# A routing stage in which VectorE runs the routing chain alone and GpSimd takes the low parts and the gating of the shared expert's products

## The chip, the cores and the metric

The kernel runs on one core of one Trainium2 chip. The metric is the device time of one execution in microseconds (us); the kernel before takes 2060.32 us as the median of 3 runs, between 2059.29 and 2061.53 us. A core has five engines, each with an instruction queue of its own that is worked off in order: TensorE (PE; its weight loads are shown as PEld), VectorE (DVE), ScalarE (ACT), GpSimd (POOL) and SyncE (SP), which here only issues DMAs. Engines wait for one another by semaphores.

## The reference

The input x has 16 batches of 256 rows by 512 columns, 4096 rows of 512 in all. An attention layer runs over it first. Its 4096 output rows go to a mixture of experts, and the result is added to x:

```python
logits = einsum('bsh,eh->bse', x, gate_w)          # 8 experts
probs = softmax(logits); top_w, top_i = top_k(probs, 2)
top_w = top_w / sum(top_w)
g, u = x @ w_gate[e], x @ w_up[e]                  # 512 -> 352
expert_out = (silu(g) * u) @ w_down[e]             # 352 -> 512
moe_out = sum over the two chosen experts of top_w * expert_out
sh = silu(x @ sw_gate) * (x @ sw_up)               # shared expert, 512 -> 1408
out = x + moe_out + (sh @ sw_down) * sigmoid(x @ shared_gate_w)
```

All is float32. The kernel gets that precision from a faster matmul format by splitting each operand into a high part (a copy rounded to that format, made by ScalarE) and a low part (operand minus high part), and by adding three products: high by high, high by low, low by high.

## The kernel before

Three stages follow one another: attention (to 735 us of the profiled execution), experts (to about 1340 us) and shared. The change is at the start of the experts stage, in the function experts, from 735 to about 852 us. Two things run there side by side.

**The routing chain** turns the logits of all 4096 rows into a list that says which row goes to which of 82 blocks of 128 slots. VectorE does it as a chain of some 65 small operations, each waiting for the one before through the helper link: softmax, the two largest per row (lines 958 to 967), the ranks within each expert (two matmuls of TensorE, rank, line 1070), the tile bounds of each expert (bounds_done, line 1001), and each row's slot (lines 1008 to 1015). Then 16 rounds build the list (hot_ones, lines 1025 and 1027): a round has two one-hot tables, token_at (4 times 82 columns) and is_row (4 times 128 columns). VectorE makes both by comparing, GpSimd multiplies token_at by the row's number (times_token, line 801), and TensorE multiplies the two tables (place_tokens, line 1076, 4 matmuls a round). Only after the last round is the list ready (ids_done). GpSimd then gathers the first tile's 256 rows (gather, lines 823 and 826) and TensorE turns them (turn, line 1121).

**The products ahead.** To keep TensorE busy meanwhile, the shared expert's gate and up products for the first 512 rows are computed here. After four turns of the rows (up_turn, line 1083) come SI = 11 steps t, each with 128 of the 1408 columns. A step has:
- load_up(t) on SP (line 739): two DMAs of 256 KB into one of two raw buffers;
- up_high(t) on ScalarE (line 861): the high part of the weights;
- up_low(t) on GpSimd (line 808): the low part. In the trace the two buffers of high and low parts are called e_hi_g and e_lo_g for even t, e_hi_u and e_lo_u for odd t, as they borrow the experts' buffers;
- up(t, 0) and up(t, 1) on TensorE (line 1089): 12 matmuls of 128x512 each for gate and up;
- silu(t) on ScalarE (line 872);
- up_h(t) on VectorE (line 946): silu times the up product, read from PSUM, into a_h;
- the store of a_h to DRAM (held, line 755).

The order of all of it is written out by hand, engine by engine. VectorE has its up_x_low (line 939, low parts of the turned rows) and its 11 up_h at fixed places within the chain. The rounds lie in the steps t = FIRST to FIRST+3, four in each, two after the gate product and two after the up product. TensorE waits for the low weights of step t (a_wlo), and before an up product for the up_h of two steps earlier. GpSimd has nothing but up_low and times_token until the list is ready. The order on SP is this:

```python
load_up(0); load_up(1); load(0)
# 9 DMAs of 512 KB: zeros into the tail of routed
for t in range(SI):
    if t + 2 < SI:
        sp.wait_ge(a_wlo, t + 1)
        load_up(t + 2)
    sp.wait_ge(a_h_done, t + 1)
    # store of a_h(t)
sp.wait_ge(lo_done, NPARTS)
load(1)
```

Here load(e) brings expert e's weights, 704 + 704 + 512 + 192 KB (lines 733 to 735). Their high parts are made by ScalarE (split, line 846), their low parts by VectorE (split, line 911). Before its first tile each expert's block of work has the split of the next expert ahead of it, on ScalarE and on VectorE, so the first tile of expert 0 waits on VectorE for the split of expert 1, and so for load(1). The tile's products are at lines 1138 (up) and 1150 (down).

## Time and profile before

| | us |
|---|---|
| median of 3 runs | 2060.32 |
| profiled execution, own time | 2059.99 |
| its span | 2058.2 |
| experts' first operations | 735.5 |
| first product ahead (line 1089) starts | 749.97 |
| last product ahead starts | 832.24 |
| first tile's down products (line 1150) start | 852.00 |

The span is the time from the first to the last instruction that the profiler saw; the execution's own time lies 1.8 us above it. Over the whole kernel TensorE is busy in 93% of the span, VectorE in 53%, ScalarE in 34% and GpSimd in 30%. Rows of the timeline give start, duration, engine, line, operation and, in brackets, how long the engine had been idle before and what released it. Matmuls overlap, so the distance between two starts says more than the duration of one.

### The profile page before, as it was taken

To read this page: it belongs to the slowest core of one execution; us is meant where nothing else is said; L and a number is where in the kernel's file an instruction comes from. 1 tells how busy PE (TensorE), PEld (TensorE's weight loads), DVE (VectorE), ACT (ScalarE), POOL (GpSimd) and SP (SyncE) were. 2 spreads that over 40 slices of the span, in tenths; PEclk is the share of its full clock that TensorE was granted. 3 is DMA by queue.
4 is the path that set the end of the run, shared out by engine and by line. 5 is a ranking of instruction groups with operands and counts; after the bars stand their busy time and mean duration, and the time that the engine had idled before them with its cause. 6 is when DMAs were issued, how large, how long until landed. Compare 5 with 4: busy or idle time off the path is not lost. (4 is left out here: it accounts for less than half of the span.)

```text
span 2058.2 us, 30150 instructions
## 1 busy us (share of the span) xinstructions
PE 1922.2 (93%) x10324; PEld 1416.7 (69%) x10325; DVE 1082.7 (53%) x1723; ACT 709.4 (34%) x1276; POOL 620.0 (30%) x444
## 2 busy tenths in 40 slices
PE   4999999999999869899999999979999999999995
PEld 2444444444444347799999999868888888888874
DVE  3788878887888548443444433343423323242334
ACT  1566666666666623232333332231010101011000
POOL 3556566666665526211111111100101001010101
PEclk6899999999999969999999999989999999999998
DMA  7776767676765063422333232162302112130204
GB/s 125 111 115 100 111 96 130 101 108 98 128 90 73 21 226 97 150 91 100 124 124 111 83 115 82 67 182 73 102 21 82 41 61 66 36 102 0 93 26 143
DMA packets 117831, 195.83 MB, mean 95 GB/s; under 512 B 11264, under 2 KB 43008, under 8 KB 117776
## 3 DMA queue, kind: packets, MB, share of 16 engines
q1 hardware_dynamic: 106736, 158.94, 34.4%
q0 software_dynamic: 11040, 36.18, 6.1%
q8 instruction: 31, 0.51, 0.1%
q14 instruction: 24, 0.20, 0.0%
HBM read 100.68 MB, written 43.25 MB: 70 GB/s over the span
## 5 line engine op out<-in xcount | busy, mean ns | idle before, releaser
L420 DVE TENSOR_REDUCE maxcol<-ps_m 128x1 f32<-128x512 f32 x512 | 336.9, 681 | 138.5 <-PE ps_m L562 133.4
L337 ACT ACTIVATE e<-ps_e 128x512 f32<-128x512 f32 x512 | 297.3, 596 | 186.5 <-PE ps_e L557 185.7
L148 POOL TENSOR_TENSOR e<-e 128x2048 f32<-128x2048 f32 x64 | 225.6, 3524 | 179.0 <-ACT e L337 178.9
L1384 DVE TENSOR_TENSOR s_h_f<-s_silu,s_ps_u 128x512 f32<-128x512 f32 x77 | 52.9, 688 | 393.5 <-PE s_ps_u L1456 344.0
L562 PE MATMUL ps_m<-kside,qside 97*128 97x512 f32 x512 | 224.3, 443 | 34.7 <-DVE maxcol L420 19.1
L1326 POOL DMA_INDIRECT s_chosen<-routed,s_slot_now x64 | 61.6, 962 | 620.9 <-DVE s_total L1430 609.6
L557 PE MATMUL ps_e<-qside,kside 98*128 98x512 f32 x512 | 236.8, 465 | 3.3 <-ACT e L337 2.1
L557 PEld LDWEIGHTS ps_e<-qside,kside 98*128 98x128 f32 x512 | 96.8, 190 | 191.8 <-ACT e L337 158.7
L1352 ACT ACTIVATE s_silu<-s_ps_g 128x512 f32<-128x512 f32 x77 | 46.0, 598 | 528.8 <-PE s_ps_g L1456 521.3
L1053 DVE TENSOR_TENSOR e_h_f<-e_silu,e_ps_h 128x256 f32<-128x256 f32 (+1 forms) x108 | 45.2, 418 | 250.1 <-ACT e_silu L894 250.1
L562 PEld LDWEIGHTS ps_m<-kside,qside 97*128 97x128 f32 x512 | 101.1, 197 | 80.6 <-DVE maxcol L420 54.6
L1467 PE MATMUL s_ps_y<-s_d_hi,s_h_hi 128*128 128x512 f32 x352 | 140.0, 398 | 10.2 <-DVE s_h_lo L1404 10.2
L1467 PE MATMUL s_ps_y<-s_d_lo,s_h_hi 128*128 128x512 f32 x352 | 138.7, 394 | 0.0
L1467 PE MATMUL s_ps_y<-s_d_hi,s_h_lo 128*128 128x512 f32 x352 | 138.7, 394 | 0.0
L455 PE MATMUL ps_num<-e,v 128*32 128x512 f32 x1024 | 138.0, 611 | 0.1
L386 DVE RECIPROCAL den<-den 128x128 f32<-128x128 f32 x128 | 119.5, 940 | 15.4 <-ACT den L268 15.4
L1456 PE MATMUL s_ps_g<-s_x_hi,s_gu_hi 128*128 128x512 f32 x308 | 121.3, 394 | 3.7 <-DVE s_d_lo L1373 3.6
L1138 PE MATMUL e_ps_h<-e_x_hi,e_hi_g 128*128 128x256 f32 (+1 forms) x432 | 122.0, 282 | 1.7 <-DVE e_x_lo L917 1.7
L1138 PE MATMUL e_ps_h<-e_x_lo,e_hi_u 128*128 128x256 f32 (+1 forms) x432 | 121.9, 282 | 0.0
L1138 PE MATMUL e_ps_h<-e_x_lo,e_hi_g 128*128 128x256 f32 (+1 forms) x432 | 121.9, 282 | 0.0
L1138 PE MATMUL e_ps_h<-e_x_hi,e_lo_g 128*128 128x256 f32 (+1 forms) x432 | 121.8, 282 | 0.0
L1138 PE MATMUL e_ps_h<-e_x_hi,e_hi_u 128*128 128x256 f32 (+1 forms) x432 | 121.6, 281 | 0.0
(233 smaller groups left out, 4189.0 us busy)
## 6 DMA issues: line engine op xcount, KB each, us to landing
routed<-e_y SPq DMA_DIRECT2D x36, 512.0 KB, 2.8
kside<-q_hi SPq DMA_DIRECT2D x64, 256.0 KB
qside<-qm_hi SPq DMA_DIRECT2D x64, 256.0 KB
x_f<-in_x SPq DMA_DIRECT2D x16, 512.0 KB, 3.5
kside<-q_lo SPq DMA_DIRECT2D x32, 256.0 KB
qside<-qm_lo SPq DMA_DIRECT2D x32, 256.0 KB
attn<-xo SPq DMA_DIRECT2D x32, 256.0 KB, 3.4
keep_rows<-attn SPq DMA_DIRECT2D x8, 1024.0 KB, 5.6
```

Of the source, the lines that this page charges most:

```text
L148: eng.tensor_tensor(into, into, e[k + 1][:, heads, :], ALU.add).then_inc(done, 1)
L337: act.activation(e[kb][:, g, :], ps_e[g % 2][:, :], ACT.Exp, scale=SCALE).then_inc(e_done, 1)
L386: dve.reciprocal(den[par][:, c], den[par][:, c]).then_inc(rd_done, 1)
L420: dve.reduce_max(maxcol[par][:, g * KB + kb:g * KB + kb + 1], ps_m[g % 2][:, :], AX.X).then_inc(max_done, 1)
L455: last = nc.tensor.matmul(ps_num[g * DK:(g + 1) * DK, :], v[n % RING][:, kb, g, :], e[kb][:, g, :], start=(kb == 0), stop=(kb == KB - 1))
L557: nc.tensor.matmul(ps_e[g % 2][:, :], kside[n][:, g, cols], qside[n][:, g, :], start=True, stop=True).then_inc(e_mm, 1)
L562: nc.tensor.matmul(ps_m[g % 2][:, :], qside[s2][0:MAXROW, g, cols], kside[s2][0:MAXROW, g, :], start=True, stop=True).then_inc(m_mm, 1)
L1138: last = nc.tensor.matmul(ps_h[t][0:width, k, :], l[k][:, m, at:at + width], r[:, m, :], start=(c == 0), stop=(c == len(terms) - 1))
L1326: pool.indirect_dma_start(out=chosen[k][s % 2][:], out_offset=None, in_=routed, in_offset=bass.IndirectOffsetOnAxis(ap=slot_now[:, k, s:s ...
L1384: dve.tensor_tensor(h_f[:], silu[:], ps_u[:], ALU.mult).then_inc(h_done, 1)
L1456: last = nc.tensor.matmul(ps[:], l[:, t, k, m, :], r[:, m, :], start=(c == 0), stop=(c == len(terms) - 1))
L1467: last = nc.tensor.matmul(ps_y[s][:], l[t % 2][:, c], r[:, t, :], start=(t == 0 and m == 0), stop=(t == NI - 1 and m == 2))
```

## The change

It does the following, all within experts.

- GpSimd computes the low parts of the turned rows (x_low_ahead) and all 11 up_h. As GpSimd is given SBUF tensors only, ScalarE makes a plain copy of each turned row block (a_x_f) beside the high part, and a plain copy of each up product (a_u).
- GpSimd's order is: x_low_ahead, up_low(0), up_low(1), then for t = 0 to 9 up_low(t + 2) and up_h(t); then the first gather; then up_h(10).
- VectorE has neither. It makes token_at with four tensor_scalar operations of 82 columns a round, which compare and multiply at once; times_token is gone.
- The rounds lie in steps 5 to 8 (FIRST = 5).
- On SP load(0) is issued at step 4 of the loop, ahead of load_up(6), and the 9 DMAs of zeros after load(1).
- TensorE turns the first tile's rows between the gate and the up product of step 10, and ScalarE makes their high part ahead of the copy of that up product. TensorE's waits are for ScalarE's copies (a_xf, a_u_done) where they were for the subtractions and up_h.

The diff; left out are declarations of semaphores, and the old place of turn, whose lines are the same as at its new one:

```diff
@@ -652,21 +652,23 @@
+    a_x_f = sb("a_x_f", [P, HT, GT], f32)
...
+    a_u = [sb(f"a_u{n}", [P, GT], f32) for n in range(2)]
...
-    a_ps_u = [ps_h[2][:].rearrange("p k s -> p (k s)"), ps_y[0][:]]
+    a_ps_u = [ps_y[n][:] for n in range(2)]
@@ -717,7 +719,8 @@
-    FIRST = 6
+    FIRST = 5
+    LOAD_FIRST = 4
@@ -741,12 +744,9 @@
         load_up(1)
-        load(0)
...
-        sp.wait_ge(consts, 8)
-        for j in range(FEWEST, NTILES):
-            sp.dma_start(routed[j * ST:(j + 1) * ST, :].rearrange("(s p) h -> p s h", p=P), zeros[:]).then_inc(filled, 16)
         for t in range(SI):
+            if t == LOAD_FIRST:
+                load(0)
...
                 sp.wait_ge(a_wlo, t + 1)
@@ -755,6 +755,9 @@
         sp.wait_ge(lo_done, NPARTS)
         load(1)
+        sp.wait_ge(consts, 8)
+        for j in range(FEWEST, NTILES):
+            sp.dma_start(routed[j * ST:(j + 1) * ST, :].rearrange("(s p) h -> p s h", p=P), zeros[:]).then_inc(filled, 16)
...
         sp.wait_ge(bounds_done, 1)
@@ -794,11 +797,11 @@
-        def times_token(m, n):
...
-            pool.wait_ge(col_hot, m + 1)
-            of = token[:].rearrange("p k b -> p (k b)")[:, RO * m:RO * (m + 1)]
-            pool.tensor_tensor(token_at[n][:], token_at[n][:], each(of, NCOL), ALU.mult).then_inc(token_hot, 1)
+        def x_low_ahead():
+            for m in range(HT):
+                pool.wait_ge(a_xf, m + 1)
+                pool.wait_ge(a_xhi, m + 1)
+                pool.tensor_tensor(a_x_lo[:, m, :], a_x_f[:, m, :], a_x_hi[:, m, :], ALU.subtract).then_inc(a_xlo, 1)
...
         def up_low(t):
@@ -807,15 +810,20 @@
-        for t in range(FIRST + 1):
-            up_low(t)
-        for t in range(FIRST, SI):
-            for m in rounds_after(t, 0):
-                times_token(m, m % 2)
-            if t + 1 < SI:
-                up_low(t + 1)
-            for m in rounds_after(t, 1):
-                times_token(m, m % 2)
+        def up_h(t):
+            pool.wait_ge(a_silu_done, t + 1)
+            pool.wait_ge(a_u_done, t + 1)
+            if t >= 2:
+                pool.wait_ge(a_stored[t % 2], 16 * (t // 2))
+            pool.tensor_tensor(a_h[t % 2][:], a_silu[t % 2][:], a_u[t % 2][:], ALU.mult).then_inc(a_h_done, 1)
...
+        x_low_ahead()
+        up_low(0)
+        up_low(1)
+        for t in range(SI - 1):
+            if t + 2 < SI:
+                up_low(t + 2)
+            up_h(t)
         pool.wait_ge(bounds_done, 1)
@@ -827,6 +835,7 @@
         gather(0)
+        up_h(SI - 1)
@@ -863,6 +872,7 @@
         for m in range(HT):
...
+            act.activation(a_x_f[:, m, :], a_ps_t[m % 2], ACT.Copy).then_inc(a_xf, 1)
         up_high(0)
...
         for t in range(SI):
@@ -870,15 +880,18 @@
+            if t == SI - 1:
+                x_high(0)
+            act.wait_ge(a_u_mm, t + 1)
+            act.activation(a_u[t % 2][:], a_ps_u[t % 2], ACT.Copy).then_inc(a_u_done, 1)
...
                 up_high(t + 2)
             if t == SI - 3:
                 split(0, 0)
...
+        act.wait_ge(a_u_done, SI)
...
-        act.wait_ge(a_u_mm, SI)
-        x_high(0)
         act.wait_ge(bounds_done, 1)
@@ -933,18 +946,6 @@
-        def up_x_low():
-            for m in range(HT):
-                dve.wait_ge(a_xhi, m + 1)
-                dve.tensor_tensor(a_x_lo[:, m, :], a_ps_t[m % 2], a_x_hi[:, m, :], ALU.subtract).then_inc(a_xlo, 1)
...
-        def up_h(t):
-            dve.wait_ge(a_silu_done, t + 1)
-            dve.wait_ge(a_u_mm, t + 1)
-            if t >= 2:
-                dve.wait_ge(a_stored[t % 2], 16 * (t // 2))
-            dve.tensor_tensor(a_h[t % 2][:], a_silu[t % 2][:], a_ps_u[t % 2], ALU.mult).then_inc(a_h_done, 1)
@@ -952,7 +953,6 @@
-        up_x_low()
@@ -966,7 +966,6 @@
-                up_h(0)
@@ -976,7 +975,6 @@
-        up_h(1)
@@ -987,7 +985,6 @@
-        up_h(2)
@@ -999,7 +996,6 @@
         dve.tensor_copy(keep["bounds"][:], bounds_f[:]).then_inc(bounds_done, 1)
-        up_h(3)
@@ -1013,32 +1009,27 @@
-            if k == 0:
-                up_h(4)
...
         def hot_ones(m, n):
...
-            of = slice(RO * m, RO * (m + 1))
-            dve.tensor_tensor(token_at[n][:], same(iota_c[:], NCOL), each(slot_col[:].rearrange("p k b -> p (k b)")[:, of], NCOL),
-                              ALU.is_equal).then_inc(col_hot, 1)
-            dve.tensor_tensor(is_row[n][:], same(iota_r[:], P), each(slot_row[:].rearrange("p k b -> p (k b)")[:, of], P),
+            cols, of = slot_col[:].rearrange("p k b -> p (k b)"), token[:].rearrange("p k b -> p (k b)")
+            for c in range(RO):
+                a = RO * m + c
+                dve.tensor_scalar(token_at[n][:, c, :], iota_c[:], cols[:, a:a + 1], of[:, a:a + 1],
+                                  ALU.is_equal, ALU.mult).then_inc(token_hot, 1)
+            dve.tensor_tensor(is_row[n][:], same(iota_r[:], P), each(slot_row[:].rearrange("p k b -> p (k b)")[:, RO * m:RO * (m + 1)], P),
...
-        for t in range(FIRST, SI):
-            for m in rounds_after(t, 0):
-                hot_ones(m, m % 2)
-            up_h(t - 1)
-            for m in rounds_after(t, 1):
-                hot_ones(m, m % 2)
-            if t == FIRST + 3:
-                dve.wait_ge(id_mm, TOPK * NBLK)
-                dve.tensor_copy(token_of[:], ps_id).then_inc(ids_done, 1)
+        for m in range(ROUNDS):
+            hot_ones(m, m % 2)
+        dve.wait_ge(id_mm, TOPK * NBLK)
+        dve.tensor_copy(token_of[:], ps_id).then_inc(ids_done, 1)
         split(0, 0)
-        up_h(SI - 1)
...
+        dve.wait_ge(a_silu_done, SI)
@@ -1071,14 +1062,14 @@
         def place_tokens(m, n):
...
-            pe.wait_ge(token_hot, m + 1)
+            pe.wait_ge(token_hot, RO * (m + 1))
...
         def up_turn(m):
...
-                pe.wait_ge(a_xlo, m - 1)
+                pe.wait_ge(a_xf, m - 1)
@@ -1088,6 +1079,15 @@
+        def turn(j):
+            pe.wait_ge(rows_in, 16 * SB * (j + 1))
+            for a in range(2):
+                for m in range(HT // 2):
+                    k = a * HT // 2 + m
+                    for s in range(SB):
+                        last = nc.tensor.transpose(ps_t[a][:, m, s * P:(s + 1) * P], rows[:, s, k * P:(k + 1) * P], ident[:])
+                last.then_inc(t_mm, 1)
...
         for m in range(HT):
@@ -1102,8 +1102,10 @@
+            if t == SI - 1:
+                turn(0)
...
-                pe.wait_ge(a_h_done, t - 1)
+                pe.wait_ge(a_u_done, t - 1)
             up(t, 1, a_ps_u[t % 2], a_u_mm)
@@ -1111,18 +1113,6 @@
         pe.wait_ge(bounds_done, 1)
...
...
...
-        turn(0)
-        pe.wait_ge(a_h_done, SI)
```

## Rows read from the trace of the kernel before

**Rows 1.** First line of the page.
```profile
span 2058.2 us, 30150 instructions
```
**Rows 2.** Waits from 735 to 850 us: total, times, longest.
```profile
PE e_ps_h L1089 <- POOL e_lo_g L808: 8.0, 2, 4.2
```
**Rows 3.** Windows: length, busy time of PE, PEld, DVE, ACT, POOL; granted clock, DMA share, GB/s.
```profile
768.16:771.90 3.74, 3.74 (x10) 2.94 (x11) 3.53 (x7) 0.00 (x0) 2.33 (x1) 0.56 0.58 175
771.90:794.50 22.60, 22.60 (x100) 18.56 (x99) 18.62 (x42) 6.64 (x8) 8.70 (x5) 1.00 0.34 105
...
838.00:844.00 6.00, 6.00 (x44) 6.00 (x43) 0.00 (x0) 0.00 (x0) 0.70 (x1) 0.81 0.95 309
852.00:857.20 5.20, 5.20 (x12) 4.12 (x13) 3.16 (x8) 0.00 (x0) 0.25 (x1) 0.50 0.99 344
```
**Rows 4.** Timeline of VectorE in the stage.
```profile
747.54 2.57 DVE L959 TENSOR_TENSOR e_eq<-e_prob,e_m 128x256 f32<-128x256 f32 x1
...
759.20 0.43 DVE L959 TENSOR_TENSOR e_eq<-e_rest,e_m 128x256 f32<-128x256 f32 x1
...
794.59 0.67 DVE L946 TENSOR_TENSOR e_a_h<-e_a_silu,e_ps_y 128x512 f32<-128x512 f32 x1
...
803.05 0.67 DVE L946 TENSOR_TENSOR e_a_h<-e_a_silu,e_ps_h 128x512 f32<-128x512 f32 x1
...
811.61 0.67 DVE L946 TENSOR_TENSOR e_a_h<-e_a_silu,e_ps_y 128x512 f32<-128x512 f32 x1
```
**Rows 5.** Timeline of ScalarE in the stage.
```profile
742.40 0.60 ACT L865 ACTIVATE e_a_x_hi<-e_ps_t 128x512 fp32r<-128x512 f32 x1 [2.79 <-PE e_ps_t L1083]
...
755.30 0.60 ACT L872 ACTIVATE e_a_silu<-e_ps_h 128x512 f32<-128x512 f32 x1 [5.66 <-PE e_ps_h L1089]
764.63 1.06 ACT L861 ACTIVATE e_hi_g<-keep_raw_gu 128x1024 fp32r<-128x1024 f32 x1 [8.73 <-DMA keep_raw_gu<-in_sw_up]
...
800.91 1.06 ACT L861 ACTIVATE e_hi_g<-keep_raw_gu 128x1024 fp32r<-128x1024 f32 x1 [5.53 <-DMA keep_raw_gu<-in_sw_up]
...
807.99 1.06 ACT L861 ACTIVATE e_hi_u<-keep_raw_gu 128x1024 fp32r<-128x1024 f32 x1 [3.15 <-DMA keep_raw_gu<-in_sw_up]
...
817.27 1.06 ACT L861 ACTIVATE e_hi_g<-keep_raw_gu 128x1024 fp32r<-128x1024 f32 x1 [3.87 <-DMA keep_raw_gu<-in_sw_up]
...
820.78 1.56 ACT L846 ACTIVATE e_hi_d<-e_raw_d 128x1024 fp32r<-128x1024 f32 x2
...
844.44 1.38 ACT L846 ACTIVATE e_hi_g<-e_raw_g 128x1408 fp32r<-128x1408 f32 x1 [8.35 <-DMA e_raw_d<-in_w_down]
```
**Rows 6.** Timeline of GpSimd in the stage.
```profile
747.48 2.35 POOL L808 TENSOR_TENSOR e_lo_g<-keep_raw_gu,e_hi_g 128x1024 fp32r<-128x1024 f32 x1 [9.38 <-ACT e_hi_g L861]
...
765.76 2.35 POOL L808 TENSOR_TENSOR e_lo_g<-keep_raw_gu,e_hi_g 128x1024 fp32r<-128x1024 f32 x1 [13.42 <-ACT e_hi_g L861]
...
827.48 0.18 POOL L823 COPY e_now<-e_token_of 128x2 uint32<-128x2 uint32 x1 [1.18 <-DVE e_token_of L1038]
```
**Rows 7.** Groups of GpSimd by line and shape over the span: busy, mean ns.
```profile
L232 POOL TENSOR_TENSOR c_lo<-c_f,c_hi 128x512 fp32r<-128x512 f32 x32 | 41.4, 1294 | 42.1 <-ACT c_hi L275 42.1
```
**Rows 8.** Timeline of SP in the stage (issues only).
```profile
743.58 9.71 SPq L748 DMA_DIRECT2D routed<-e_zeros  x9
...
833.81 0.44 SPq L733 DMA_DIRECT2D e_raw_g<-in_w_gate  x1
```
**Rows 9.** Timeline of TensorE at the stage's end.
```profile
804.04 0.98 PE L1076 MATMUL e_ps_r<-e_token_at,e_is_row 128*128 128x82 f32 x8
...
826.88 0.48 PE L1089 MATMUL e_ps_h<-e_a_x_hi,e_hi_g 128*128 128x512 f32 x1
...
832.24 0.40 PE L1089 MATMUL e_ps_h<-e_a_x_hi,e_lo_g 128*128 128x512 f32 x1
834.24 1.10 PE L1121 MATMUL e_ps_t<-e_ident,e_rows 128*128 128x128 f32 x8 [1.60 <-DMA e_rows<-attn,e_now]
...
852.00 0.79 PE L1150 MATMUL e_ps_y<-e_hi_d,e_h_hi 128*128 128x512 f32 x1 [3.85 <-DVE e_h_lo L1057]
```

More of the change, by code:

```diff
@@ L660, in experts @@
     a_ps_g = [ps_h[n][:].rearrange("p k s -> p (k s)") for n in range(2)]
-    a_ps_u = [ps_h[2][:].rearrange("p k s -> p (k s)"), ps_y[0][:]]
+    a_ps_u = [ps_y[n][:] for n in range(2)]
     a_rows_in, a_raw_in, a_stored = sem("a_rows_in"), [sem(f"a_raw_in{n}") for n in range(2)], [sem(f"a_stored{n}") for n in range(2)]
     a_t_mm, a_g_mm, a_u_mm = sem("a_t_mm"), sem("a_g_mm"), sem("a_u_mm")
-    a_xhi, a_xlo, a_whi, a_wlo = sem("a_xhi"), sem("a_xlo"), sem("a_whi"), sem("a_wlo")
-    a_silu_done, a_h_done = sem("a_silu_done"), sem("a_h_done")
+    a_xf, a_xhi, a_xlo, a_whi, a_wlo = sem("a_xf"), sem("a_xhi"), sem("a_xlo"), sem("a_whi"), sem("a_wlo")
+    a_silu_done, a_u_done, a_h_done = sem("a_silu_done"), sem("a_u_done"), sem("a_h_done")
     chain, shifted, expd, both, ranked, copied, bounds_done = (sem(n) for n in (
         "chain", "shifted", "expd", "both", "ranked", "copied", "bounds_done"))
-    row_hot, col_hot, token_hot, id_mm, ids_done = (sem(n) for n in ("row_hot", "col_hot", "token_hot", "id_mm", "ids_done"))
+    row_hot, token_hot, id_mm, ids_done = (sem(n) for n in ("row_hot", "token_hot", "id_mm", "ids_done"))
     base, consts, raw_in = sem("base"), sem("consts"), sem("raw_in")
@@ L1113, in _ @@
         pe.sem_inc(y_mm, SB)
-        def turn(j):
-            pe.wait_ge(rows_in, 16 * SB * (j + 1))
-            for a in range(2):
-                for m in range(HT // 2):
-                    k = a * HT // 2 + m
-                    for s in range(SB):
-                        last = nc.tensor.transpose(ps_t[a][:, m, s * P:(s + 1) * P], rows[:, s, k * P:(k + 1) * P], ident[:])
-                last.then_inc(t_mm, 1)
-        turn(0)
-        pe.wait_ge(a_h_done, SI)
         def start(e, n, first):
```

## The prediction

> **What bounds the kernel now.** I started from the page's first line, which gives the sum its base: the span is 2058.2 us [rows 1], the execution's own time 2059.99, so 1.8 us lie around it. The change touches 735 to 852 us only, so everything is counted there, and from one fixed point: the start of the first tile's down products, 852.00 [rows 9]. What comes after it is the same code on the same data, and I carry it over whole.
>
> The timelines say who sets the pace. In the windows TensorE takes 22.60 us for 100 matmuls at a granted clock of 1.00, 0.226 us each, with no idle [rows 3]; a step of 24 is 5.4 us. That holds for steps 3 to 6. From step 7 on the routing rounds pace the steps: two up_h lie 8.56 us apart (803.05 and 811.61) [rows 4]. Before that the stage loses time once: step 2's weights reach ScalarE only at 764.63, after 8.73 us of idle [rows 5], because their load was issued behind 9.71 us of zero DMAs [rows 8]; TensorE waits up to 4.2 us for the low part [rows 2] and restarts at a clock of 0.56 over 3.74 us [rows 3]. At the end TensorE finishes the last product at 832.64 [rows 9], but the down products wait for VectorE, which splits expert 1's weights first: load(1) is issued at 833.81 [rows 8] and its data frees ScalarE at 844.44 [rows 5], 10.6 us later. From there to 852.00 are 7.6 us [rows 5, 9]. So each microsecond by which load(1) is issued later moves the whole rest of the kernel.
>
> **The start of the stage.** ScalarE's copies begin at 742.40 [rows 5]; two of at most 0.60 us have to be done before GpSimd can subtract the first block, 743.6. GpSimd needs 1.29 us for two inputs of 128x512 [rows 7], four of them 5.2, and 2.35 for up_low(0) [rows 6]: 751.1, where it was 747.48 + 2.35 = 749.83. So 1.3 us later. The gate product of step 0 took until 755.30 [rows 5], about 5.4 us at the low clock, so now to 756.5, and the up product (12 x 0.226 = 2.7) to 759.2. Moving load(0) and the zeros away brings step 2's weights in time: the load is issued at 751.1 and the slowest such wait below is 5.65 us. The idle and the slow restart before step 2 go, a gain of some 4 us at that point.
>
> **A closed loop that was open before.** This step decides. SP is in order: it issues load_up(t+3) only after the store of a_h(t), so after up_h(t). Before, up_h(t) was VectorE's and needed nothing but the products of step t. Now it stands on GpSimd behind up_low(t+2), which needs ScalarE's up_high(t+2), which needs the data of load_up(t+2). So each load is issued only after the previous load's data has arrived, been rounded, subtracted, and after one more multiply. One turn is:
> - from the end of up_h to ScalarE on fresh weights, through store, two issues and landing: 803.72 to 807.99 = 4.27 us, 812.28 to 817.27 = 4.99, 795.26 to 800.91 = 5.65 [rows 4, 5]. I take 4.6, between the two short ones, as GpSimd is not in a long operation then;
> - ScalarE's up_high until GpSimd starts, 764.63 to 765.76 = 1.13 [rows 5, 6];
> - up_low 2.35 [rows 6]; up_h on GpSimd 1.29 [rows 7] for 0.67 on VectorE [rows 4].
>
> Sum 9.4 us a step, with ends 9.0 and 10.4. TensorE's own 5.4 us lie inside it; so do the rounds, 4 x 4 matmuls a step at 0.98 / 8 = 0.12 us each [rows 9], together 7.4 in steps 5 to 8, and even the restart at the low clock (some 2 us) mostly. The chain of VectorE is finished sooner without its up_h, but nobody waits for that: the list was and is needed at the rounds, and their pace is now the loop's.
>
> The loop starts with up_h(0). It ends 0.6 (copy a_u) + 1.13 + 2.35 + 1.29 = 5.4 us after 759.2, at 764.6. up_low(3) is ready at 764.6 + 4.6 + 1.13 + 2.35 = 772.7; TensorE could have begun step 3 at about 771 (steps 1 and 2 and the rank products). Seven turns to step 10 are 65.8 us.
>
> **load(0) inside the loop.** It is issued ahead of load_up(6), and the queue is worked off in order. load(0) and load_up(6) are 2112 + 512 KB, just the bytes of load(1) with the 512 KB gather beside it, which took 10.6 us (833.81 to 844.44) at 309 GB/s [rows 3, 5, 8]. With the store before it 11.0 instead of 4.6: 6.4 us more, with ends 4 (if load_up slips past part of it) and 8. Step 10's gate product thus starts at X = 772.7 + 65.8 + 6.4 = 844.9; before it was 826.88 [rows 9]. That is 18.0 later.
>
> **The end of the stage.** ScalarE went from up_high(10) at 817.27 to the end of split(0, 0) at 822.34, 5.1 us [rows 5]. up_high(10) starts at X - 3.5, so it is free at X + 1.6; silu(9) and the copy a_u(9), 0.6 each, end at X + 2.8 and up_h(9) at X + 4.1. The gather stands behind it. From its first copy to TensorE's turn are 834.24 - 827.48 = 6.76 us [rows 6, 9]: turn at X + 10.9, where TensorE has been idle since X + 2.7. The turn takes 1.1 us at full clock [rows 9] and 2.0 at half, the last up product 2.7, or 5.2 at the 0.43 us a matmul that the window at clock 0.50 shows [rows 3]; I take 4.1, as the clock comes back on the way. It ends at E = X + 16.7; before, it was X + 5.8. Then a_u 0.6, up_h(10) 1.3, store 0.4, so load(1) goes out at E + 2.4, where it was 833.81 - 832.64 = 1.2. With 10.6 and 7.6 us as before the down products start at E + 20.6 = X + 37.3 = 882.2. The early turn and x_high(0) win nothing, as load(1) ends the wait. The zeros come behind load(1) in the same queue: 4.7 MB, some 15 us, done before the first tile's result is stored, and load(2) behind them has four more tiles' time; I count nothing, and up to 5 us if they slow load(1).
>
> 882.2 - 852.0 = +30.2. 2059.99 + 30.2 = 2090.2; the median lies 0.3 above the profiled execution, so 2090.5.
>
> Where a VectorE operation with two SBUF inputs meets GpSimd's subtraction, the trace shows the one behind it held up: e_eq takes 2.57 us beside the up_low of 747.48 and 0.43 alone [rows 4, 6]. The Trainium skill's page SBUF — State Buffer, section "Who interferes with whom", has the rule for it: the pair of ports is locked for a whole instruction, and whoever comes second waits fully. That speaks against the change, because GpSimd is now on the critical loop and VectorE isn't: if GpSimd is the second each time, two operations a step in steps 5 to 8 wait out up to 0.67 us each and two up_h at the end up to 1.6 us of split, at most 8 us more, 2098. The 2.35 us taken above contain one such meeting, so by the row I add nothing.
>
> **Rivals.**
> - *The loop does not govern, TensorE stays the bound.* It would need load_up(t+3) to go out before the data of t+2 is used up; against it stand the order of the two queues and the 4.27 us at least from up_h to data. Step 2 at 764.6 + 1, eight steps of 5.4 and 64 round matmuls (7.8): X = 816.7; up_h(9) at X + 2.1, turn at X + 8.9, E = X + 14.1, down products at 851.4: -0.6, so 2059.7. Not slower. It decides if a turn costs less than 5.4 us. 6%.
> - *TensorE stays at 1.2 GHz*, since it idles 4 of 9.4 us in each step. For: 0.50 in the 5.2 us after the 3.85 us idle at 852 [rows 3, 9]. Against: after 4.2 us of idle the low clock lasted 3.74 us and then it was 1.00 for 22.6 [rows 3]. A step would be 24 x 0.43 = 10.4 us, rounds 15 us more in all; 72.8 + 15 replace 65.8 + 6.4 and X comes 15.6 later: 2106. 7%. The Trainium skill, TensorE: Matmul & The Clock Gate, section "HAM oscillation", tells of a kernel whose bursts between DMA waits start at the low clock every time.
> - *The DMAs collide*: zeros slow load(1) and its gather, or load(0) costs 8: +5 to +7, 2096. 10%.
> - *Every term at its low end*: 9.0 a turn (-2.8), load(0) 4 (-2.4), the end of the stage at full clock (-2.4): 2083. 12%.
>
> **How the numbers follow.** The forecast has 65%. The range 2078 to 2104 takes in the low and the colliding case with a few us for sizes between the ends. 0.2% is 4 us, about what a measurement can tell: faster 3% and same 4% come from the first rival and a part I have not seen; slower 93%.
>
> **What would show it.** In the trace after: up_low and up_h back to back on GpSimd, then idle released by ScalarE for about 5.5 us a step, ScalarE released by the weights' DMA; TensorE idle ahead of the gate product in steps 3 to 10, about 16 us between up_low(5) and up_low(6), 9.4 else; 8 us idle before the turn; load(1) issued near 864; down products near 882. Wrong if TensorE runs steps 3 to 10 at 5.4 us with no idle, or if the step is much longer than 10.4.

## The result, and the profile after

The kernel after takes 2091.32 us (median of 4 runs, 2089.87 to 2091.89), the kernel before 2060.12 (2059.29 to 2061.53). The ratio is 1.0148, with a 95% interval of 1.0132 to 1.0163: 1.5% slower. The forecast was 2090.5, in a range of 2078 to 2104. The profiled execution took 2090.99, in which the span is 2089.2 [rows 1 for before].

From the start of the first tile's down products on, the kernel takes 1206.2 us before and 1205.4 after. What comes ahead of the stage differs by 0.6 (t0 below). So the 31 us lie between t0 and the first down product, a stretch that takes 116.5 us before and 147.7 after.

First the waits of the stage, by engine (waiting instruction, what released it, total us, times, longest), of the kernel after:

```profile
POOL e_lo_g L811 <- ACT e_hi_g L870: 37.6, 5, 13.4
ACT e_hi_g L870 <- DMA keep_raw_gu<-in_sw_up: 29.7, 4, 13.7
ACT e_hi_u L870 <- DMA keep_raw_gu<-in_sw_up: 22.7, 4, 7.2
...
PE e_ps_h L1080 <- POOL e_lo_g L811: 18.6, 3, 9.4
...
PE e_ps_t L1089 <- DMA e_rows<-attn,e_now: 12.3, 2, 7.9
```

Read against the data flow: TensorE waits for GpSimd's low part, GpSimd for ScalarE's high part, ScalarE for the weights' DMA. TensorE's wait for the low part, the fourth of these rows, stood at 8.0 us before [rows 2]. What the DMA waits for is not in this view; the queues show it. GpSimd's timeline of the kernel after (start, duration, idle before and what ended it); the kernel before's is in [rows 6]:

```profile
789.78 2.38 POOL L811 TENSOR_TENSOR e_lo_u<-keep_raw_gu,e_hi_u 128x1024 fp32r<-128x1024 f32 x1 [5.62 <-ACT e_hi_u L870]
792.12 1.28 POOL L818 TENSOR_TENSOR e_a_h<-e_a_silu,e_a_u 128x512 f32<-128x512 f32 x1
806.80 2.34 POOL L811 TENSOR_TENSOR e_lo_g<-keep_raw_gu,e_hi_g 128x1024 fp32r<-128x1024 f32 x1 [13.40 <-ACT e_hi_g L870]
809.10 1.27 POOL L818 TENSOR_TENSOR e_a_h<-e_a_silu,e_a_u 128x512 f32<-128x512 f32 x1
815.85 2.38 POOL L811 TENSOR_TENSOR e_lo_u<-keep_raw_gu,e_hi_u 128x1024 fp32r<-128x1024 f32 x1 [5.48 <-ACT e_hi_u L870]
818.19 1.26 POOL L818 TENSOR_TENSOR e_a_h<-e_a_silu,e_a_u 128x512 f32<-128x512 f32 x1
...
843.28 2.42 POOL L811 TENSOR_TENSOR e_lo_g<-keep_raw_gu,e_hi_g 128x1024 fp32r<-128x1024 f32 x1 [5.58 <-ACT e_hi_g L870]
845.65 5.29 POOL L818 TENSOR_TENSOR e_a_h<-e_a_silu,e_a_u 128x512 f32<-128x512 f32 x2
850.88 1.17 POOL L831 COPY e_now<-e_token_of 128x2 uint32<-128x2 uint32 x1
```

SP's queue (issues only; before: [rows 8]):

```profile
793.43 0.34 SPq L755 DMA_DIRECT2D held<-e_a_h  x1
793.81 0.43 SPq L736 DMA_DIRECT2D e_raw_g<-in_w_gate  x1
...
796.81 0.53 SPq L742 DMA_DIRECT2D keep_raw_gu<-in_sw_up  x1
810.40 0.34 SPq L755 DMA_DIRECT2D held<-e_a_h  x1
...
865.01 0.43 SPq L736 DMA_DIRECT2D e_raw_g<-in_w_gate  x1
...
867.64 10.76 SPq L760 DMA_DIRECT2D routed<-e_zeros  x9
```

ScalarE (before: [rows 5]):

```profile
805.66 1.06 ACT L870 ACTIVATE e_hi_g<-keep_raw_gu 128x1024 fp32r<-128x1024 f32 x1 [13.72 <-DMA keep_raw_gu<-in_sw_up]
...
814.71 1.06 ACT L870 ACTIVATE e_hi_u<-keep_raw_gu 128x1024 fp32r<-128x1024 f32 x1 [7.01 <-DMA keep_raw_gu<-in_sw_up]
...
862.60 0.60 ACT L886 ACTIVATE e_a_u<-e_ps_y 128x512 f32<-128x512 f32 x1 [2.58 <-PE e_ps_y L1080]
876.23 1.38 ACT L855 ACTIVATE e_hi_g<-e_raw_g 128x1408 fp32r<-128x1408 f32 x1 [13.04 <-DMA e_raw_d<-in_w_down]
```

Put side by side, the three views close a ring. up_h on GpSimd ends at 810.37 (809.10 + 1.27); SP issues its store 0.03 later and then the next weights; ScalarE has them at 814.71; GpSimd subtracts at 815.85 and multiplies at 818.19, to 819.45. The next turn starts there. Each engine in the ring is idle for more than half of it. The turns, from one end of up_h to the next, are 9.35, 9.04, 9.24, then 16.97 with load(0) in it, then 9.08, 9.11 and 9.14.

TensorE (before: [rows 9]), and three windows (before: [rows 3]; length, busy time of PE, PEld, DVE, ACT, POOL; granted clock, DMA share, GB/s):

```profile
782.99 0.79 PE L1080 MATMUL e_ps_h<-e_a_x_hi,e_hi_g 128*128 128x512 f32 x1 [3.29 <-POOL e_lo_g L811]
...
809.19 0.79 PE L1080 MATMUL e_ps_h<-e_a_x_hi,e_hi_g 128*128 128x512 f32 x1 [9.43 <-POOL e_lo_g L811]
...
820.40 0.64 PE L1067 MATMUL e_ps_r<-e_token_at,e_is_row 128*128 128x82 f32 x4 [2.68 <-DVE e_is_row L1023]
...
857.41 1.97 PE L1089 MATMUL e_ps_t<-e_ident,e_rows 128*128 128x128 f32 x8 [7.89 <-DMA e_rows<-attn,e_now]
...
883.79 0.79 PE L1140 MATMUL e_ps_y<-e_hi_d,e_h_hi 128*128 128x512 f32 x1 [6.29 <-DVE e_h_lo L1048]
```
```profile
799.80:809.20 9.40, 0.01 (x1) 0.01 (x1) 2.71 (x9) 2.03 (x3) 2.40 (x2) 0.62 0.44 121
809.20:818.00 8.80, 8.51 (x36) 6.99 (x36) 3.90 (x7) 2.14 (x3) 3.32 (x2) 0.82 0.29 89
818.00:843.00 25.00, 18.12 (x93) 14.81 (x94) 20.86 (x45) 5.25 (x7) 8.77 (x6) 1.00 0.31 95
```

In steps 3 to 6 and ahead of the turn TensorE is idle where the forecast put it: it waits 1.61, 3.29, 0.90 and 9.43 us for the low part of steps 3 to 6, and 7.89 us for the gathered rows. After 3.29 and after 9.43 us it restarts at the lower of its two levels (matmuls 0.43 us apart until 788.3 and until about 812) and is then back at 1.00. In steps 7 to 10 the forecast had it idle ahead of the gate product too, and there it is not. In the third window, which holds the gate products of steps 7 to 9, TensorE is idle for 6.9 of 25 us, in five gaps of 0.9 to 2.7 us, and none of them is released by the low part: all five end with VectorE's is_row, as the row at 820.40 does. In these steps TensorE would otherwise wait for the ring; something that the forecast did not price has filled that wait, and at step 10 a little more than filled it. It is VectorE (before: [rows 4]):

```profile
815.04 0.68 DVE L1023 TENSOR_TENSOR e_is_row<-e_iota_r,e_slot_row 128x512 fp32r<-128x512 f32 x1
815.64 4.10 DVE L1021 TENSOR_SCALAR e_token_at<-e_iota_c,e_slot_col,e_token 128x82 fp32r<-128x82 f32 x4
...
820.27 1.01 DVE L1021 TENSOR_SCALAR e_token_at<-e_iota_c,e_slot_col,e_token 128x82 fp32r<-128x82 f32 x4
```

Four one-hots take 1.01 us alone and 4.10 us when they start together with GpSimd's pair, up_low from 815.85 and up_h to 819.45; the second of them took 2.42 us, just as long as up_low beside it, and the third 1.30, as long as up_h, where the other two took 0.31 each. So each of GpSimd's two instructions holds up one one-hot. TensorE's 2.68 us of idle at 820.40 follow from it. In this kernel the ring hides all but some 0.9 us of it (the start of step 10, below), and e1 and e2 lay it open.

### The profile page after: what moved, and what is told of

The parts are those of the page before. It is cut to its first block and busy times, and to the rows that moved or that the text cites. A ratio compares the mean times of both kernels' runs of the same rounds, so it can differ in the third digit from the quotient of the medians.

```text
span 2089.2 us, 30198 instructions
## 1 busy us (share of the span) xinstructions
PE 1926.3 (92%) x10324; PEld 1419.7 (68%) x10325; DVE 1082.5 (52%) x1756; ACT 716.5 (34%) x1291; POOL 624.9 (30%) x443
## 5 line engine op out<-in xcount | busy, mean ns | idle before, releaser
L1128 PE MATMUL e_ps_h<-e_x_lo,e_hi_u 128*128 128x256 f32 (+1 forms) x432 | 121.8, 282 | 0.0
```

The costliest lines, as they stand in the source:

```text
L1128: last = nc.tensor.matmul(ps_h[t][0:width, k, :], l[k][:, m, at:at + width], r[:, m, :], start=(c == 0), stop=(c == len(terms) - 1))
```

## The experiments

Each kernel is read at the same points of its profiled execution, counted from t0, the stage's first GpSimd instruction: the list of rows is ready, load(1) is issued, the first down product starts. What follows "down" is 1203.5 to 1206.5 us in all of them. Profiles give single executions; the medians decide. The runs of e5, e7, e8, e10, e11 and e12 spread over 8 to 13 us, those of after, e1, e2, e3, e6 and e9 over 2 to 5. Each ratio is against the kernel before on the same chip, whose medians were 2060.1 to 2060.7.

| kernel | median us | ratio to before, 95% | list | load(1) | down |
|---|---|---|---|---|---|
| before | 2060.1 | | 91.6 | 98.3 | 116.5 |
| after | 2091.3 | 1.0132 to 1.0163 | 105.0 | 128.9 | 147.7 |
| e1 GpSimd: up_h(t) ahead of up_low(t+2) | 2077.2 | 1.0064 to 1.0098 | 92.1 | 114.5 | 133.0 |
| e2 SP: store one step later | 2082.0 | 1.0084 to 1.0124 | 95.6 | 118.5 | 137.5 |
| e3 load(0) at its old place | 2083.9 | 1.0094 to 1.0128 | 97.5 | 121.8 | 140.6 |
| e4 before, zeros behind load(1) | 2057.0 | 0.9967 to 0.9987 | 88.5 | 95.2 | 112.4 |
| e5 = e1 + e3 | 2082.8 | 1.0072 to 1.0114 | 99.2 | 121.6 | 140.7 |
| e6 load(1) before the last stores | 2088.6 | 1.0113 to 1.0147 | 104.5 | 115.9 | 144.5 |
| e7 up_h back on VectorE | 2068.7 | 1.0024 to 1.0048 | 92.3 | 105.6 | 124.3 |
| e8 = e7 + x_low on VectorE + load(0) early | 2066.5 | 1.0018 to 1.0043 | 89.0 | 104.8 | 123.8 |
| e9 after, turn(0) behind the last up product | 2079.1 | 1.0066 to 1.0100 | 105.5 | 121.6 | 138.6 |
| e10 = e8 + e9 | 2066.6 | 1.0005 to 1.0034 | 92.1 | 104.6 | 122.2 |
| e11 = e5, rounds from step 6 | 2081.9 | 1.0063 to 1.0125 | 102.6 | 120.6 | 139.6 |
| e12 = e10, rounds from step 6 | 2062.0 | 0.9992 to 1.0021 | 94.3 | 101.0 | 119.6 |

**e1 and e2: open the ring, once at GpSimd, once at SP.** Both leave every instruction in place and only exchange two neighbours in one queue.

```
e1, GpSimd's loop:          e2, SP's loop:
+   up_h(t)                     load_up(t + 2)
    up_low(t + 2)           -   store a_h(t)
-   up_h(t)                 +   store a_h(t - 1)
```

> The kernel after, with one swap on GpSimd: up_h(t) stands ahead of up_low(t+2) instead of behind it. Same operations, same engines. The closed-loop theory: the load for step t+3 now needs only up_h(t), so it goes out about 2 us after the products of step t and its low part is ready 10 us after them, just as TensorE comes to it. TensorE's idle ahead of the gate product in steps 3, 4, 5, 7 goes (6 us and the slow restarts), step 6 keeps a wait of about 5 us for load(0); the rounds may hold steps 5 to 8 at 8 to 9 us. The last gate product starts 10 to 20 us earlier, total 2071 to 2081 us. Rival (the cost is in the operations themselves: GpSimd's multiply of 1.3 us for 0.7, and operations of VectorE and GpSimd that shut each other out): nothing of that changes, total 2088 to 2093.

> The kernel after, with one change on SyncE: the store of a_h(t) is issued after the load for step t+3 instead of before it, so the load no longer waits for up_h(t). GpSimd's order is as it was. The closed-loop theory: cut at this other point the loop is open too; loads come about a step earlier, the same 10 to 20 us are won, total 2071 to 2081. If it matters on GpSimd only that up_low is in time ahead of up_h (an order theory), this one stays at 2088 to 2093.

e1 brought 14.1 us (stage 14.7), e2 9.3 (stage 10.2), which leaves e2 1 us above the range expected of both. In e1 the ring is gone: before the rounds GpSimd's up_h follow at 5.5 and 6.4 us (760.90, 766.39, 772.75, 778.25, 783.74), and its idle ahead of them ends with TensorE's product or ScalarE's copy of it. Only step 6's up_low still waits 6.79 us, for the weights queued behind load(0). So the closed ring is real, and it is the two queue orders that close it. But the medians stay 17 and 21 us above before's on the same chip (2060.7), where a stage without the ring should be level with it. In the steps with rounds e1 shows what stands behind (its VectorE, then GpSimd, ScalarE and TensorE):

```profile
807.04 4.11 DVE L1021 TENSOR_SCALAR e_token_at<-e_iota_c,e_slot_col,e_token 128x82 fp32r<-128x82 f32 x4 [0.87 <-PE e_ps_r L1067]
811.08 0.68 DVE L1023 TENSOR_TENSOR e_is_row<-e_iota_r,e_slot_row 128x512 fp32r<-128x512 f32 x1
...
817.23 4.12 DVE L1021 TENSOR_SCALAR e_token_at<-e_iota_c,e_slot_col,e_token 128x82 fp32r<-128x82 f32 x4 [0.87 <-PE e_ps_r L1067]
```
```profile
807.39 1.35 POOL L818 TENSOR_TENSOR e_a_h<-e_a_silu,e_a_u 128x512 f32<-128x512 f32 x1 [6.50 <-PE e_ps_y L1080]
808.70 2.38 POOL L811 TENSOR_TENSOR e_lo_g<-keep_raw_gu,e_hi_g 128x1024 fp32r<-128x1024 f32 x1
...
817.58 1.35 POOL L818 TENSOR_TENSOR e_a_h<-e_a_silu,e_a_u 128x512 f32<-128x512 f32 x1 [6.49 <-PE e_ps_y L1080]
```
```profile
811.81 0.64 PE L1067 MATMUL e_ps_r<-e_token_at,e_is_row 128*128 128x82 f32 x4 [1.52 <-DVE e_is_row L1023]
```

Every 10.2 us the same picture: TensorE frees a buffer, VectorE starts on the next one-hots and in the same moment GpSimd takes up_h and up_low, 1.35 + 2.38. The one-hots take 4.11 us instead of 1.01 and TensorE waits for them. The weights are there (ScalarE needed no DMA in these steps). Before, a step with rounds took 8.56 [rows 4]. This is a second limit, close behind the first. e1 also keeps the early turn and its wait, 5.81 us here.

**e3: load(0) back ahead of the loop.** One line moved: load(0) directly after load_up(1).

> The kernel after, with load(0) back at the start, behind load_up(1), instead of inside the loop at step 4. The turn with load(0) in it took 16.97 us in the trace after where its neighbours take 9.1, so the theory of load(0) inside the closed loop expects 7.9 us less, total 2083 to 2084, and all turns 9.1. Rival (load(0) is hidden, the rounds would have held that step anyway): less than 3 us won, 2088 to 2091.

2083.9, as the ring theory has it: no turn of 17 us is left (up_h(0) to up_h(8) start 9.1 to 9.5 us apart), and 7.4 us of the median go, 7.1 in the stage.

**e4: the kernel before with only its zeros moved** behind load(1).

```
         load_up(1)
         load(0)
-        nine DMAs of zeros
         loop: load_up(t + 2), store a_h(t)
         load(1)
+        nine DMAs of zeros
```

> The kernel before, with only the 9 zero DMAs moved behind load(1); load(0) stays at the start, VectorE keeps its up_h. It tells what this part of the change is worth alone. Theory: step 2's weights arrive in time, so 4.2 us of idle and about 1.6 us of slow restart go; total 2054 to 2056 against 2060. Rival (the zeros cost at their new place as much as at the old, by slowing load(1) or the gathered rows): no difference, 2059 to 2062.

2057.0, 0.1 to 0.3% below before: the only kernel here that beats it, and 1 us above the range expected. The high part of step 2 is ScalarE's at 756.76, where before it waited 8.73 us for the DMA until 764.63 [rows 5]:

```profile
756.76 1.06 ACT L861 ACTIVATE e_hi_g<-keep_raw_gu 128x1024 fp32r<-128x1024 f32 x1 [2.21 <-PE e_ps_h L1089]
```

At "down" this is 4.1 us, at the median 3 to 4. The zeros cost nothing visible at their new place: load(1)'s data arrives 9.6 us after its issue (830.01 to 839.60), not later than before's 10.6 [rows 5, 8].

**e5 and e11: the two repairs together, then the rounds one step later.** e5 is e1 with load(0) early; e11 sets FIRST from 5 to 6 in it.

> The kernel of e1_pool_order (2077.2 us) with load(0) back at the start as well. In e1 the steps with rounds are 10.2 us long though the weights come in time: VectorE's operations for the rounds wait out GpSimd's 3.7 us of up_h and up_low in each step. Theory that this lock is the second limit right behind the loop: load(0) matters only until the first round (TensorE waits 4.0 us there for VectorE, not for weights), so 0 to 3 us are won, total 2074 to 2077, and the steps with rounds stay at 10.2. If loads still set the pace, the 7.4 us of e3 come again: 2070.

> The kernel of e5 (GpSimd's order swapped, load(0) at the start, 2082.8 us) with the rounds in steps 6 to 9 as before the change. e5 was no faster than e1 though its weights come in time: TensorE reached the first round 5.9 us before VectorE's chain was through, and two of the next steps ran at a granted clock of 0.74 and 0.86, 13.1 and 11.8 us long instead of 10.2. Theory: with one more step of products ahead of the rounds that idle is filled and the clock stays, 8 to 10 us won, 2073 to 2075. If the rounds are slow for their own sake (lock only), the step merely changes sides, 0 to 3 us, 2080 to 2083.

Both missed: 2082.8 and 2081.9, 5 us above e1 alone. With the weights in time TensorE arrives early at the first round and stands for the routing chain, 6.01 us, against 4.03 in e1:

```profile
793.48 1.05 PE L1066 MATMUL e_ps_r<-e_token_at,e_is_row 128*128 128x82 f32 x4 [6.01 <-DVE e_is_row L1022]
```

After it e5 goes on at a mixed clock. The same window in e1 and then in e5 (columns as in [rows 3]):

```profile
805.00:815.00 10.00, 7.58 (x41) 6.15 (x40) 9.13 (x21) 2.14 (x3) 3.70 (x2) 1.00 0.27 79
```
```profile
805.00:815.00 10.00, 8.08 (x30) 6.76 (x31) 6.24 (x20) 1.23 (x3) 0.64 (x2) 0.66 0.17 50
```

The steps of e5 take 13.1, 11.8 and 10.2 us, those of e1 10.2 each. e11 was to remove the idle and did so only in part: 3.68 us are left, clocks of 0.66 to 0.84 follow, and the steps are 13.1 and 11.8 again. So in these profiles what arrives earlier is lost to the longer idle and to a lower clock. Both profiles are of slower executions of their kernels (2085.8 in a spread of 2077.6 to 2086.2 for e5, 2085.9 in 2075.4 to 2088.1 for e11), so how far the clock alone explains the medians is not shown. Why e1 came back to 1.00 after 4.03 us of idle and e11 did not after 3.68 stays open.

**e6: load(1) out before the last store.** SP issues it as soon as expert 0 is split, ahead of its wait for a_h(10).

> The kernel after, with load(1) issued before the last store's wait, as soon as VectorE has split expert 0's weights (852.6 in the trace after) instead of after up_h(10) (865.0); the zeros stay behind the store. Theory that load(1) ends the wait for the first down products (883.8): it lands 12 us earlier, TensorE's 6.3 us of idle there go, and the next limit is its own tile 0 and turn(1): 8 us won less what the gathered rows lose beside load(1), total 2082 to 2086. Rival (the early turn and the gather set the end): no change, 2089 to 2092.

13 us earlier at the issue, 3.2 at "down", 2.7 at the median. That misses the range by 2.6 us and lies nearer to the rival, no change. The next waits took over, both for gathered rows:

```profile
858.96 1.97 PE L1090 MATMUL e_ps_t<-e_ident,e_rows 128*128 128x128 f32 x8 [9.67 <-DMA e_rows<-attn,e_now]
878.13 1.97 PE L1090 MATMUL e_ps_t<-e_ident,e_rows 128*128 128x128 f32 x8 [5.05 <-DMA e_rows<-attn,e_now]
```

The first wait was 7.89 in after. From the gather's first copy to this turn it takes 9.57 us (849.39 to 858.96) where after takes 6.53 (850.88 to 857.41), with load(1) issued between, at 851.15; that load(1) slows it is likely, and not shown alone. The second turn ends its wait later too (878.13 against 875.53), in a stage that starts 0.8 earlier, though load(1) has landed by then. The down products follow it without idle. load(1)'s late issue is thus not by itself the price of the end of the stage.

**e7 and e8: the operations back one after the other.** e7 gives up_h back to VectorE, reading PSUM; the copies a_u go with it. e8 also gives x_low back and moves load(0) up. The fused one-hots, FIRST = 5, the place of the zeros and the early turn stay.

> The kernel after, with up_h back on VectorE at its old places (reading PSUM, no copy a_u on ScalarE); the rest of the change stays. Closed-loop theory: the load no longer stands behind up_low, as in e1, and GpSimd has 1.3 us a step less with which it can shut VectorE out: e1's gain of 14 us and some 1.3 us in each of four steps with rounds, less 0.7 of up_h on VectorE, and load(1) 1 us earlier: 2070 to 2076, steps with rounds 8.5 to 9.7 us. If GpSimd's order alone counts and not its load, it equals e1, 2077.

> e7, with the low parts of the turned rows back on VectorE too and load(0) back at the start: what is left of the change are the zeros behind load(1), the fused compare and multiply on VectorE, rounds from step 5 and the early turn. Theory: each part that lengthened the critical path is gone, so it is near the kernel before with late zeros (2057), 1 to 4 us less or more as four narrow tensor_scalar a round are shorter (1.54 us a round) than the ping-pong with GpSimd: 2053 to 2062. If the early turn or the narrow operations cost more than thought, 2063 to 2070.

e7 returns 22.7 of the 31.2 us, the largest single part by far and more than the 15 to 21 expected: the ring, of which e1 alone gave 14.1 back, and with it the longer lock. With up_low alone on GpSimd the one-hots that it meets take 3.1 us, not 4.1. e8 adds 2 us and stays at 2066.5, above the 2053 to 2062 of its theory and inside its rival's range.

**e9 and e10: turn(0) and x_high(0) behind the last up product**, in after and in e8.

```
 TensorE, step 10:   gate products
-                    turn(0)
                     up products
+                    turn(0)
```

> The kernel after, with the first tile's turn and its high part back at their old place, behind the last up product; all else as changed. Theory that load(1) sets the end and that the early turn delays it: the last up product no longer waits behind the turn (TensorE idle 7.9 us ahead of it in the trace after), up_h(10) is then held only by the gather in GpSimd's queue, its store and load(1) go out about 8 us earlier (865.0 to 857), so do the down products: total 2082 to 2085. Rival (the turn is hidden work won, as its place suggests): 2 to 4 us slower, 2093 to 2095.

> The kernel of e8 (up_h and x_low on VectorE, load(0) at the start, 2066.5 us), with the turn back behind the last up product. In the traces e8 has the list of rows as early as e4 (89.0 and 88.5 us after the stage's start) but needs 34.8 us instead of 23.9 from there to the down products. Theory that this is the early turn: 8 to 11 us won, 2055 to 2059, even with e4 (2057), so the fused one-hot operations and the earlier rounds are worth nothing. Rival (rounds from step 5, which leave two steps behind them, cost it): under 3 us won, 2064 to 2067.

In after the early turn costs 12.3 us at the median and 9.1 in the stage, 3 us more than the expected range allows; in e8 nothing at the median and 1.6 in the stage. The expectation for e10, 2055 to 2059, fell. The difference is where the list stands. In after the gather is queued on GpSimd behind up_h(8) and up_h(9), which VectorE's split blocks (5.29 us for two), and TensorE's last up product, a_h(10) and load(1) all stand behind the turn that waits for it. In e8 the list is there 16 us earlier, and TensorE waits only 2.49 us ahead of its turn, not 7.89. In e9 load(1) goes out 7.4 us earlier than in after:

```profile
858.65 1.97 PE L1088 MATMUL e_ps_t<-e_ident,e_rows 128*128 128x128 f32 x8 [6.07 <-DMA e_rows<-attn,e_now]
...
874.68 0.49 PE L1138 MATMUL e_ps_y<-e_hi_d,e_h_hi 128*128 128x512 f32 x1 [0.75 <-DVE e_h_lo L1047]
```

The turn itself is 1.2 us later than in after, the down products 9.1 earlier: they wait 0.75 us where after waits 6.29.

**e12: e10 with the rounds at steps 6 to 9 again.** up_h(4) goes back between the two parts of the slot numbers, as before. Against e4 it then differs in who makes the one-hots (VectorE alone, fused, instead of VectorE and GpSimd in turn) and, with that, in where GpSimd's up_low stands. Two leftovers of the change were not tried alone: the up product's PSUM buffers, and a wait of ScalarE that is gone ahead of x_high(0).

```
-    FIRST = 5
+    FIRST = 6
```

> e10 with the rounds at steps 6 to 9 instead of 5 to 8, and up_h(4) between the two parts of the slot numbers, as the kernel before has them; the one-hots stay fused on VectorE. In e10 the list is ready at t0 + 92.1 and load(1) goes out at t0 + 104.6, 12.5 us later, because the two steps 9 and 10 stand behind the rounds; with the rounds from step 6 only one does, as in before, where it is 6.7. Theory (the place of the rounds is what is left of the loss): load(1) 6.7 to 7.5 us behind the list, the list 0 to 2 us later (TensorE no longer idles 2.3 us ahead of the first round), so load(1) at t0 + 99 to 101 and down at t0 + 117 to 119; median 2060 to 2063, level with before and some 4 us above e4. Rival (the fused one-hots on VectorE, locked out for 3.1 us a step by GpSimd's subtraction, are what is left): the list comes about 5 us later than in e10, load(1) stays near t0 + 104 and the median at 2066.

2062.0, level with before; list, load(1) and median as expected to within 0.1, "down" 0.6 above it. One step less stands behind the list (load(1) 6.7 us after it, 12.4 in e10). What is left against e4, 5.8 us at load(1), is put down to the fused form. Its rounds, VectorE of e12:

```profile
813.70 0.67 DVE L931 TENSOR_TENSOR e_a_h<-e_a_silu,e_ps_y 128x512 f32<-128x512 f32 x1
...
819.30 1.02 DVE L1014 TENSOR_SCALAR e_token_at<-e_iota_c,e_slot_col,e_token 128x82 fp32r<-128x82 f32 x4 [1.86 <-PE e_ps_r L1066]
820.23 0.69 DVE L1016 TENSOR_TENSOR e_is_row<-e_iota_r,e_slot_row 128x512 fp32r<-128x512 f32 x1
820.84 3.10 DVE L1014 TENSOR_SCALAR e_token_at<-e_iota_c,e_slot_col,e_token 128x82 fp32r<-128x82 f32 x4
...
824.46 0.67 DVE L931 TENSOR_TENSOR e_a_h<-e_a_silu,e_ps_y 128x512 f32<-128x512 f32 x1
```

From up_h to up_h a step is 10.76 us (813.70 to 824.46); in e4 it is 8.5 to 9.4. In each step GpSimd's up_low meets the last of the four groups of one-hots between two up_h (3.10 us, the others 1.0). In e4 GpSimd's own multiply stands between, and in two of the four steps up_low then runs while VectorE waits for TensorE (GpSimd, then VectorE, of e4):

```profile
798.70 2.36 POOL L808 TENSOR_TENSOR e_lo_g<-keep_raw_gu,e_hi_g 128x1024 fp32r<-128x1024 f32 x1
...
801.22 0.50 DVE L1025 TENSOR_TENSOR e_token_at<-e_iota_c,e_slot_col 128x328 fp32r<-128x328 f32 x1 [2.48 <-PE e_ps_r L1076]
```

In the other two an operation of VectorE is held here as well (is_row 2.88 us at 790.61, token_at 2.26 at 808.61).

**The sum.** Read at "down", one change after the other: after 147.7; up_h back to VectorE -23.4 (e7); x_low and load(0) -0.6 (e8); turn -1.6 (e10); rounds from step 6 -2.6 (e12); one-hots shared again -7.2 (e4); zeros at their old place +4.1 (before), 116.5. Each step is the difference of two single profiles, and such an execution lies up to 4.5 us from its kernel's median (e4's: 2052.5 and 2057.0), so the small steps are not told from zero; the order matters too, as the turn's 1.6 here and 9.1 in e9 show. By medians the same row is -22.7, -2.2, +0.1, -4.6, -5.0 and +3.2.

## Why the prediction was right

**The ring.** It was forecast at 9.4 us a turn, in a range of 9.0 to 10.4; six turns without load(0) took 9.04 to 9.35, mean 9.16. Its terms: up_h to ScalarE 4.6, measured 4.3 to 4.6; ScalarE to GpSimd 1.13, measured 1.14; up_low 2.35, measured 2.34 to 2.46; up_h 1.29, measured 1.26 to 1.30. e1 and e2 show that it is the cause. What was wrong is how far it reaches: it paces the low parts throughout, but TensorE waits for them only in steps 3 to 6, not up to step 10.

**load(0).** The forecast was 6.4 us more for one turn. It was 16.97 - 9.16 = 7.8, near the upper end of 8: the term of the sum that was sized worst. From the end of up_h(3) to ScalarE on the new weights it took 12.26 us, not 11.0. This term was too small by 1.4; e3 gave 7.4 back. The turns were set 0.24 too long each, which by luck cancels it: seven turns and load(0) took 71.9 us where 72.2 stood.

**The start of step 10.** X was set at 844.9, by up_low(10) alone. up_low(10) was done at 845.70; 0.6 of the difference is that the stage starts later. But TensorE began only at 846.56 and without any idle before: the rounds of step 8, with four one-hots locked to 3.65 us, had put its own work 0.9 us behind the weights. At that point the two limits were level, by chance.

**The end of the stage.** The turn was set at X + 10.9 and came at X + 10.85 (857.41), in part by luck: ScalarE's copy a_u(9) was done at X + 1.6 and not X + 2.8, and the lock on up_h(8) and up_h(9) took the 1.2 us back, so that up_h(9) ended at X + 4.4 where 4.1 stood. The last up product ended about X + 16.0, where 16.7 stood, as the low clock lasted for the turn and two matmuls only. load(1) went out 2.4 after it, as written; its data took 11.2 us, not 10.6, and the down products came 7.6 after that, as written. 883.79 against 882.2.

**The zeros and step 2.** The gain was set at some 4 us, and the zeros' new place at nothing. e4 shows 4.1 in the stage and no cost. In after the gain is there, step 2's gate product starts at 766.45, but the ring takes it.

**The early turn.** "The early turn and x_high(0) win nothing" understates it. Its wait was in the sum, as the idle from X + 2.7 to X + 10.9, but it was not named as a cost of that edit. e9 shows what it costs in after: 9 us in the stage, 12 at the median.

**The lock between VectorE and GpSimd.** The forecast asked who comes second on GpSimd's side, and added nothing. For the ring that was right: GpSimd's times are unchanged there (2.34 to 2.46 and 1.26 to 1.30 us). At the end up_h(8) and up_h(9) took 5.29 us for two, 2.7 more, just under the 3.2 that was named. What was not priced is the other side: VectorE's one-hots stretched fourfold. In after the one-hot of 815.87 starts 0.02 us behind up_low and is held for 2.42 us; at 845.65 it is up_h that starts behind VectorE's split, and up_h is held. The Trainium skill, SBUF — State Buffer, section "Who interferes with whom", says that issue order, and not the kind of operation, decides which engine blocks, and lists tensor_scalar among the VectorE operations that can take the shared pair; these rows agree with both.

**The rivals.** That the loop does not govern is refuted by GpSimd's idle, released by ScalarE in every step, and by e1. But its price, 2059.7, was wrong, and this is the step of the forecast that failed: it took 5.4 us a step and 7.8 us for all round matmuls, 7.4 us for a step with rounds, and put the fused one-hots at nothing. With the ring opened e1 took 2077.2, 17 us above it: its steps with rounds take 10.2 us, 2.8 more each, and TensorE waits 4.03 us for the routing chain ahead of the first round. TensorE staying at its lower level did not happen in after (1.00 from 818 to 843). DMAs colliding was worth at most 1.4 at load(0) and 0.6 at load(1). Of the low case's three terms the turns went half of the way (-1.7 where it had -2.8), the end of the stage a third (-0.7 of -2.4), and load(0) the other way.

So the time came out because the longest ring was found and priced from rows, and because its small errors cancelled. The ring hid the rest: with the ring opened, the change still costs 17 us.

## What to carry to other kernels

When an operation moves to another engine, follow what its in-order queue now puts ahead of it: if one of the things ahead needs a load, and the load is issued only after this operation's result is stored, the pipeline has become a ring whose length is the sum of all its latencies, and exchanging two neighbours in either queue opens it. Opening the longest ring shows the next limit, so price each edit also for the case in which the largest cost is gone. Before work is given to GpSimd next to narrow VectorE operations, look at what will run beside them in each step: GpSimd gets in between two of them. Here 1 us of one-hots became 4, although the group had begun 0.2 us ahead of GpSimd.

## What the runs showed of the hardware

- Four VectorE tensor_scalar of 128x82 take 1.01 us alone, 3.1 beside one GpSimd subtraction of 2.4 us, 4.1 beside that and a multiply of 1.3. Each GpSimd instruction holds one of the four until it has ended, and the next GpSimd instruction holds the next (2.42 and 1.30 us within 815.64 to 819.74 in after).
- Neither side is safe: GpSimd's 128x512 multiply took 1.29 us alone and 5.29 for two beside VectorE's split, whose 128x1408 subtraction took 2.67 to 2.71 instead of 1.62.
- After 3.29 us of idle TensorE restarted at the lower level (782.99, matmuls 0.43 us apart until 788.3); after 1.61 at 773.92 one matmul was slow at most. After 6.01 us (e5) and 3.68 us (e11) of idle ahead of the rounds, granted clocks of 0.66 to 0.84 lasted for some 30 us, with TensorE busy for 69 to 95% of the time in windows of 10 us; e1, after 4.03 us, was back at 1.00 by 797 and stayed there at 76% busy. What tells the two apart is open.
- A gather of rows with load(1) issued beside it took 9.57 us from its first copy to TensorE's turn (e6), without load(1) 6.53 (after) and 6.71 (e9).
